# Gate logits computed inside the value matmuls, and routed chunks scaled ahead of the next layer norm

## The chip, the cores and the metric

The program runs on one core of one Trainium2 chip. The metric is device time in microseconds, and smaller is better. The median of three runs of the kernel before is 1293.35 us (1288.67 to 1294.41).

## The reference, cut to what matters

Two layers follow each other over 16 sequences of 512 positions with 128 channels. Each layer normalises its input and adds an attention and a feed-forward branch to it. The edits stand in the first layer of the two, which the code calls `layer0`. It computes, for each sequence:

```
xn  = layernorm(x)
qk  = silu(xn @ wqk + bqk);  q, k = qk * gamma + beta      # two sets of gamma, beta
v   = silu(xn @ wv + bv)
att = causal( 0.5 * (1 + erf(scaled q k' + bias)) )
scores  = sigmoid(xn @ gate')                # 8 experts, 512 x 8
weights = top-2 in the better group of 4, by scores + corr, normalised to sum 1
routed  = relu2(xn @ w1e') @ w2e' @ fc2', weighted by expert   # relu2(r) = max(r,0)^2
shared  = relu2(xn @ up') @ down'
x = x + att @ v + routed + shared
```

The second layer (`layer1`) is causal attention with 16 heads and a feed-forward part with a low-rank adapter chosen by a gate. The diff doesn't touch it.

## The kernel before, in words

Each engine runs one written-out program; semaphores join them. `over_sequences` runs a loop of 18 turns. In turn i three stages work at once: sequence i (`s`) is normalised and transposed, sequence i-1 (`a`, flag `on[1]`) goes through its projections, its gate and its hidden layers, and sequence i-2 (`b`, flag `on[2]`) is routed and summed into the output. So turns 2 to 15 carry all three stages. Turn 1 has no sequence to route, turn 16 none to normalise. An engine never reorders its instructions: the order of the work is that of the lines in each engine's `turn`.

TensorE, one turn (L420 to L490): transpose the expert weights of `b` into PSUM bank BC1 (L428); project qk (L436); hidden chunk 1 (`hidden`, L382); broadcast expert-weight chunk 0 over the partitions (`spread`, L395, into bank BC0 for even chunks, BC1 for odd); the value matmuls into bank X, four tiles of 128 positions (L443); hidden 2; spread 1; the gate matmuls, four tiles of 8 columns into bank BC0 (L454); hidden 3; scores, with spread 2 and 3 and hidden 4 among them; hidden 5 to 8; then the output of `b`, four tiles of 128 positions, each the attention (L410), the shared part (L412) and the routed part (L416), all summed in bank Y. The routed part waits at its first tile for `rh`, the finished routed chunks. After the first tile stand the four transposes of the normalised `s` into bank X (L489). A float32 matmul is issued as two passes, so four tiles are eight instructions in the trace.

VectorE, one turn (L588 to L664): add Y to the residual of the previous turn (L664); statistics of `s` (L595, L601); `uq` (L609); `scaled(b, 0)`; q (L618); `vt`, the value sum with its bias out of bank X (L624); `scaled(b, 1)`; and then a mix of `normalise` (L583, tiles 0, 1 and later 2, 3), `gating` in 14 steps (L505 to L549), `biased` (L572, the scores with their bias out of PSUM) and the last two `scaled`. `scaled(b, c)` (L562) multiplies routed chunk c by its broadcast weight out of BC into `rw`, which has two buffers, chunk c in buffer c % 2.

GpSimd, one turn (L264 to L297): the reciprocal deviation (L269, L270), k (L277), the affine step on the attention (L281), `routed(b, 0)` (L262), v (L293), `routed(b, 1..3)`. `routed(b, c)` multiplies `rw` by the hidden chunk once more into `rh`, so it follows `scaled(b, c)`; `scaled(b, c)` in turn waits for `routed(b, c-2)` to free the buffer.

ScalarE, one turn (L326 to L365): copy the transposed weights (L333), the sigmoid for qk (L340), relu 1 and 2 (L310), the sigmoid of `vt` (L349), squares 1 and 2 (L323), the sigmoid of the gate (L353), relu 3 and 4, squares 3 and 4, relu 5 to 8 (L315), erf (L365).

Of the kernel before, what the change touches and what calls it, by code (L numbers as in the profile page):

```python
# [19 lines left out]
P = 128  # L20
# [22 lines left out]
    ("fc1", D), ("w1", HID), ("w2", HID), ("fc2", D), ("table", 1),  # L43
    ("lora_b", HID),

    ("wqk", D), ("wv", D), ("bqk", 1), ("gamma0", 1), ("gamma1", 1), ("beta0", 1), ("beta1", 1),
    ("bv", S), ("gate", E0), ("corr", NT * E0), ("up", HID), ("down", HID),
]
PARAMS1 = [
    ("wq", D), ("wk", D), ("wv", D), ("wo", D),  # L50
# [61 lines left out]
def layer0(nc, resid, x_d, prm0_d, cst0_d, cst, skew_d, for_layer1, lora_w):  # L112
    with ExitStack() as ctx:
# [112 lines left out]
        gate_ps, gate_ok, hid_ps, relu_ok, hs_ok = sem("gate_ps"), sem("gate_ok"), sem("hid_ps"), sem("relu_ok"), sem("hs_ok")  # L226
# [73 lines left out]
        @block.scalar  # L300
        def _(act):
            def relu(a, g):

                act.wait_ge(hid_ps, 8 * a.i + g)
                src = G[(9 * a.par + g) % 2][:, :]
                if g <= NC:

                    if past(NC * a.i + g - 2):
                        act.wait_ge(hs_ok, NC * a.i + g - 2)
                    nc.scalar.activation(hr[:, g % 2, :], src, ACT.Relu).then_inc(relu_ok, 1)  # L310
                else:
# [12 lines left out]


            def turn(act, s, on):  # L326
                a, b = s.back(1), s.back(2)
                if on[2]:
                    act.wait_ge(wT_ps, b.i + 1)

                    if past(NC * (b.i - 1)):
                        act.wait_ge(bc_ps, NC * (b.i - 1))
                    nc.scalar.activation(wT[:, b.par, :], BC[1][:, 0:S // 2].bitcast(BF16), ACT.Copy  # L333
                                         ).then_inc(wT_ok, 1)
                if on[1]:
                    act.wait_ge(qk_ps, a.i + 1)

                    if past(a.i):
                        act.wait_ge(uq_ok, a.i)
                    nc.scalar.activation(sigq[:, :], G[(9 * a.par) % 2][:, :], ACT.Sigmoid, bias=prm("bqk")  # L340
                                         ).then_inc(sigq_ok, 1)
                    relu(a, 1)
                if on[1]:
                    relu(a, 2)
                    act.wait_ge(vt_ok, a.i + 1)

                    if past(a.i):
                        act.wait_ge(v_ok, a.i)
                    nc.scalar.activation(sigv[:, :], vt[:, :], ACT.Sigmoid).then_inc(sigv_ok, 1)  # L349
                    square(a, 1)  # L350
                    square(a, 2)
                    act.wait_ge(gate_ps, a.i + 1)
                    nc.scalar.activation(gts[:, a.par, :, :], BC[0][:, 0:NT * E0].rearrange("p (t e) -> p t e", e=E0),  # L353
                                         ACT.Sigmoid).then_inc(gate_ok, 1)
                    relu(a, 3)
                    relu(a, 4)
                    square(a, 3)
                    square(a, 4)
                    for g in range(NC + 1, 2 * NC + 1):
                        relu(a, g)  # L360
                    act.wait_ge(z_ok, 3 * (a.i + 1))

                    if past(a.i - 1):
                        act.wait_ge(y_ps, a.i - 1)
                    nc.scalar.activation(att[:, a.par, :], wsc[:, :], ACT.Erf).then_inc(erf_ok, 1)  # L365
            over_sequences(act, turn, 2, 3)

        @block.tensor
        def _(pe):
# [50 lines left out]
            def turn(pe, s, on):  # L420
# [18 lines left out]
                if on[2]:  # L439
                    spread(b, 0)  # L440
                if on[1]:
                    for t in range(NT):
                        mm = pe.matmul(X[:, t * P:(t + 1) * P], xnT[:, a.par, t * P:(t + 1) * P], prm("wv"),  # L443
                                       start=True, stop=True)
                    mm.then_inc(v_ps, 1)
                    hidden(a, 2)
                if on[2]:
                    spread(b, 1)
                if on[1]:

                    if past(NC * (a.i - 1) + 1):
                        pe.wait_ge(rw_ok, NC * (a.i - 1) + 1)
                    for t in range(NT):
                        mm = pe.matmul(BC[0][:, t * E0:(t + 1) * E0], xnT[:, a.par, t * P:(t + 1) * P], prm("gate"),  # L454
                                       start=True, stop=True)
                    mm.then_inc(gate_ps, 1)
                    hidden(a, 3)
                    pe.wait_ge(q_ok, a.i + 1)
                    pe.wait_ge(k_ok, a.i + 1)

                    if past(3 * a.i):
                        pe.wait_ge(z_ok, 3 * a.i)
                    scores(a, 0, Z[0], 0)
                if on[2]:
                    if on[1]:
                        pe.wait_ge(gate_ok, a.i + 1)
                    spread(b, 2)
                if on[1]:
                    scores(a, 1, Z[1], 0)
# [10 lines left out]
                for t in range(NT):  # L480
                    if on[2]:
                        output(b, t)
                    if t == 0 and on[0]:
                        pe.wait_ge(xn_ok, s.i + 1)

                        if past(s.i):
                            pe.wait_ge(vt_ok, s.i)
                        for i in range(NT):
                            mm = pe.transpose(X[:, i * P:(i + 1) * P], xn[:, s.par, i, :], identf)  # L489
                        mm.then_inc(xT_ps, 1)  # L490
# [3 lines left out]
        def _(dve):  # L494
            dve.wait_ge(const_ok, 3)

            def gating(a, k):
# [3 lines left out]
                score, parts = gts[:, a.par, :, :], lambda m: w3[:, :, m * E0:(m + 1) * E0]  # L501
                grp = sfc[:, :, :].rearrange("p t (g e) -> p (t g) e", e=E0 // 2)
                if k == 0:
                    dve.wait_ge(gate_ok, a.i + 1)
# [83 lines left out]
            def turn(dve, s, on):  # L588
# [22 lines left out]
                if on[2]:  # L611
                    scaled(b, 0)
                if on[1]:
                    dve.wait_ge(uq_ok, a.i + 1)
# [5 lines left out]
                    dve.wait_ge(v_ps, a.i + 1)  # L620

                    if past(a.i):
                        dve.wait_ge(v_ok, a.i)
                    nc.vector.tensor_tensor(vt[:, :], X[:, :], prm("bv"), ALU.add).then_inc(vt_ok, 1)  # L624
                if on[2]:
                    scaled(b, 1)

                if on[0]:
                    normalise(s, x, (0, 1))
                if on[1]:  # L630
                    gating(a, 0)
                    biased(a, 0)
                    gating(a, 1)
                if on[0]:
                    normalise(s, x, (2, 3))
                if on[1]:
                    gating(a, 2)
                    gating(a, 3)
                if on[2]:
                    scaled(b, 2)  # L640
                if on[1]:
                    gating(a, 4)
                    biased(a, 1)
                    gating(a, 5)
                if on[2]:
                    scaled(b, 3)
                if on[1]:
                    gating(a, 6)
                    biased(a, 2)
                    gating(a, 7)  # L650
# [712 lines left out]
def layout0(np, v):  # L1363
# [2 lines left out]
    tiled = lambda a, n: np.broadcast_to(np.tile(a, n), (P, n * a.size))  # L1366
    chunks = lambda a: a.reshape(NC, P, -1).transpose(1, 0, 2).reshape(P, -1)
    return pack(np, PARAMS0, {
        "wqk": v["L0_attn_wqk"], "wv": v["L0_attn_wv"], "bqk": col(v["L0_attn_bqk"]),
        "gamma0": col(v["L0_attn_gamma"][0]), "gamma1": col(v["L0_attn_gamma"][1]),  # L1370
        "beta0": col(v["L0_attn_beta"][0]), "beta1": col(v["L0_attn_beta"][1]),
        "bv": tiled(v["L0_attn_bv"], NT), "gate": v["L0_ffn_gate"].T, "corr": tiled(v["L0_ffn_corr_bias"], NT),
        "up": v["L0_ffn_up_w"].T, "down": chunks(v["L0_ffn_down_w"].T),
        "fc1": v["L0_ffn_fc1_w"], "w1": v["L0_ffn_w1"].transpose(2, 0, 1).reshape(LAT, HID),
        "w2": v["L0_ffn_w2"].transpose(1, 0, 2).reshape(LAT, HID), "fc2": v["L0_ffn_fc2_w"].T,
# [64 lines left out]
```

## Time and profile before

| what | value |
|---|---|
| profiled execution, its own time | 1292.53 us |
| its span, first to last instruction | 1290.7 us |
| median of the three runs | 1293.35 us |
| TensorE busy over the span | 1127.7 us, 87% |
| VectorE busy | 776.1 us, 60% |
| ScalarE busy | 592.3 us, 46% |
| GpSimd busy | 506.2 us, 39% |
| granted TensorE clock, mean over the span | 0.939 |

Busy shares are means over a program of two very different halves. The loop of `layer0` runs from about 25 us to about 425 us of the span, so the busy shares of a single turn have to be read from a stretch of their own. A start time in the rows below is microseconds from the span's start, and the second number is how long the line's instructions lasted, from the first start to the last end. Several instructions of one engine may be in flight, so the next line can start before the last has ended; the distance of two starts is the time that the engine's queue needed.

### The profile page before, as it was taken

Reading aid. Unit: us, or ns where it says so; the run is one execution under the profiler, and the core shown is the slowest. Engines: PE = TensorE matmul, PEld = TensorE weight load, DVE = VectorE, ACT = ScalarE, POOL = GpSimd, SP = SyncE. Lnnn points to the kernel's source line nnn. Section 1 sums busy time; section 2 is a strip of 40 time slices with the busy share of each in tenths; the row PEclk is TensorE's granted clock in tenths of the full one; section 3 lists DMA queues with packets and bytes.
Section 4 is the critical chain, followed back from the end, with each engine's and each line's share of the span. In section 5 each row is a group of like instructions: output and inputs, shape, how many; then the busy total and the mean of one; then the engine's idle time right before and its main releaser. Section 6 shows DMA issues by size and latency. Waiting matters only on the chain.

```text
span 1290.7 us, 25466 instructions
## 1 busy us (share of the span) xinstructions
PE 1127.7 (87%) x10270; PEld 675.8 (52%) x10286; DVE 776.1 (60%) x1589; ACT 592.3 (46%) x802; POOL 506.2 (39%) x476
## 2 busy tenths in 40 slices
PE   2999999999998548999999999999999999997764
PEld 1576676676676324445545545545545545543322
DVE  2867767768754318666666755765765765655400
ACT  0534434434432101555555655665565665554361
POOL 0435335335334444542552562462363364350000
PEclk9999999999999769899999999999999999997686
DMA  5000000000000043334534433533533533542112
GB/s 185 17 10 17 9 9 17 9 9 17 1 2 1 22 90 74 82 89 92 122 91 108 109 105 90 126 97 82 125 104 83 118 107 95 102 114 66 35 54 59
DMA packets 83182, 88.53 MB, mean 69 GB/s; under 512 B 11495, under 2 KB 65784, under 8 KB 82936
## 3 DMA queue, kind: packets, MB, share of 16 engines
q1 hardware_dynamic: 68520, 61.58, 21.1%
q10 hardware_dynamic: 14544, 25.32, 5.7%
q8 instruction: 82, 1.34, 0.4%
q14 instruction: 36, 0.29, 0.1%
HBM read 43.28 MB, written 34.41 MB: 60 GB/s over the span
## 4 chain that ended last, share of the span: by engine, by line
PE 41%; DVE 12%; DMA 5%; issue 3%; ACT 2%; POOL 1%; SPq 1%; POOLq 0%; DVEq 0%
PE l_AVB L1098 14%; PE l_MB L1038 7%; DVE l_negmax L1221 6%; PE l_TB L1081 4%; DMA l_Q<-l_mT 3%; PE l_MB L1056 3%; PE l_X L1175 3%; PE l_G L1153 3%; DVE l_negmax L1226 2%; PE l_TB L1056 2%; DVE l_negmax L1223 2%; PE l_G L1167 1%; PE l_X L1144 1%; PE l_G L1124 1%; PE l_G L1126 1%
## 5 line engine op out<-in xcount | busy, mean ns | idle before, releaser
L970 ACT ACTIVATE l_E<-l_TB 128x1024 f32<-128x1024 f32 x310 | 317.7, 1025 | 319.6 <-PE l_TB L1056 319.5
L1221 DVE TENSOR_REDUCE l_negmax<-l_MB 128x2 f32<-128x1024 f32 x124 | 151.7, 1223 | 73.6 <-PE l_MB L1056 72.9
L1098 PE MATMUL l_AVB<-l_E,l_V 128*16 128x512 f32 (+3 forms) x2048 | 179.6, 499 | 2.8 <-ACT l_E L970 2.8
L1223 DVE TENSOR_REDUCE l_negmax<-l_MB 128x2 f32<-128x768 f32 x124 | 118.7, 957 | 78.9 <-PE l_MB L1056 78.9
L1038 PE MATMUL l_MB<-l_K,l_Q 48*128 48x512 bf16 x992 | 123.9, 308 | 38.8 <-DVE l_negmax L1221 12.7
L1226 DVE TENSOR_REDUCE l_negmax<-l_MB 128x4 f32<-128x1024 f32 x62 | 75.9, 1225 | 124.2 <-PE l_MB L1056 124.2
L1081 PE MATMUL l_TB<-l_Q,l_K 51*128 51x512 bf16 x992 | 123.3, 306 | 29.7 <-DMA l_Q<-l_mT 22.9
L908 POOL TENSOR_SCALAR l_mparts<-l_negmax 128x64 bf16<-128x64 f32 x16 | 6.2, 388 | 327.3 <-DVE l_negmax L1226 327.3
L1038 PEld LDWEIGHTS l_MB<-l_K,l_Q 48*128 48x128 bf16 x992 | 33.7, 94 | 168.4 <-DVE l_negmax L1221 80.6
L884 POOL TENSOR_TENSOR l_rope<-l_rope,consts_sb 128x1024 f32<-128x1024 f32 x32 | 75.3, 2353 | 111.5 <-DMA l_rope<-l_rope 111.5
L1098 PEld LDWEIGHTS l_AVB<-l_E,l_V 128*16 128x16 f32 x2048 | 58.3, 105 | 112.0 <-issue 93.6
L262 POOL TENSOR_TENSOR l_rh<-l_rw,l_rr 128x512 f32<-128x512 f32 x64 | 82.8, 1296 | 55.1 <-DVE l_rw L562 55.1
L1056 PE MATMUL l_TB<-l_mask_kq,l_identb 64*128 64x64 bf16 x620 | 95.1, 231 | 0.0
L1056 PE MATMUL l_MB<-l_mask_qk,l_identb 64*128 64x128 bf16 x620 | 94.5, 230 | 0.0
L1056 PE MATMUL l_TB<-l_mask_kq_swap,l_ident_swap 64*128 64x64 bf16 x620 | 92.3, 231 | 0.0
L1056 PE MATMUL l_MB<-l_mask_qk_swap,l_ident_swap 64*128 64x128 bf16 x620 | 91.9, 230 | 0.0
L416 PE MATMUL Y<-l_w2f,l_rh 128*128 128x128 f32 x512 | 69.7, 279 | 18.4 <-POOL l_rh L262 18.4
L1175 PE MATMUL l_X<-params_sb,l_hid 128*128 128x128 f32 x512 | 76.6, 288 | 0.2
L1153 PE MATMUL l_G<-l_xnT,params_sb 128*128 128x512 f32 x128 | 74.3, 665 | 0.0
L416 PEld LDWEIGHTS Y<-l_w2f,l_rh 128*128 128x128 f32 x512 | 62.6, 193 | 21.4 <-POOL l_rh L262 21.4
L664 DVE TENSOR_TENSOR resid<-resid,Y 128x512 f32<-128x512 f32 x16 | 11.0, 687 | 103.8 <-PE Y L416 103.8
L333 ACT ACTIVATE l_wT<-BC 128x512 bf16<-128x512 bf16 x16 | 9.5, 596 | 130.8 <-PE BC L428 130.8
(178 smaller groups left out, 2360.3 us busy)
## 6 DMA issues: line engine op xcount, KB each, us to landing
head_rows<-l_avs ACTq DMA_DIRECT2D x64, 256.0 KB, 2.7
qk_parts<-l_parts SPq DMA_DIRECT2D x32, 384.0 KB, 3.7
l_Q<-qk_parts SPq DMA_DIRECT2D x192, 64.0 KB
l_K<-qk_parts SPq DMA_DIRECT2D x192, 64.0 KB
l_rope<-l_rope SPq DMA_DIRECT2D x64, 128.0 KB, 2.1
resid<-x SPq DMA_DIRECT2D x16, 256.0 KB, 2.8
l_heads<-head_rows SPq DMA_DIRECT2D x16, 256.0 KB, 3.7
l_normed<-recip_rows ACTq DMA_DIRECT2D x16, 256.0 KB, 3.3
```

The source lines that it names most:

```text
L262: nc.gpsimd.tensor_tensor(rh[:, c, :], rw[:, c % 2, :], rr[:, b.par, c, :], ALU.mult).then_inc(rh_ok, 1)
L416: mm = pe.matmul(out, rh[:, c, q], w2f[:, c, :], start=False, stop=(c == NC - 1))
L970: nc.scalar.activation(E[:, j % 2, 1024 * n:1024 * n + 1024], banks[:, :, :].rearrange("p b c -> p (b c)"), ACT.Exp, scale=SCALE).then_inc ...
L1038: pe.matmul(banks[:, h % 2, lo:lo + w], Q[rows, m.par, g, qt * P:w], K[rows, m.par, g, 0:w], start=i < 2, stop=False, skip_group_check=True)
L1056: mm = pe.matmul(out, ident[lanes, :], rhs, start=False, stop=half == 1, skip_group_check=True)
L1081: pe.matmul(banks[:, h % 2, lo:lo + w], K[rows, t.par, g, kb * P:(kb + 1) * P], Q[rows, t.par, g, kb * P:S], start=i < 2, stop=False, skip ...
L1098: mm = pe.matmul(AVB[32 * h:32 * h + VW, kb * P:S], V[:, t.par, kb, 4 * q + h, :], E[:, buf, c:c + w], start=(kb == 0), stop=(kb == NT - 1))
L1153: pe.matmul(G[c % 2][:, :], prm("wi")[:, c * P:(c + 1) * P], xnT[:, :], start=True, stop=False)
L1175: mm = pe.matmul(X[:, i * P:(i + 1) * P], hid[:, c, i * P:(i + 1) * P], prm("wof")[:, c * D:(c + 1) * D], start=(c == 0), stop=(c == NC - 1))
L1221: last = red(negmax[:, m.par, 3, h:h + 2], banks[:, :, :], AX.X, ALU.max, negate=True)
L1223: red(negmax[:, m.par, 2, h:h + 2], banks[:, :, 0:384], AX.X, ALU.max, negate=True)
L1226: last = red(negmax[:, m.par, 1, 4 * j:4 * j + 4].rearrange("p (h b) -> p b h", b=2), banks[:, :, :].rearrange("p b (h n) -> p b h n", n=2 ...
```

## The change

The gate weight becomes eight more columns of the value weight (`wv_gate`, 136 columns). The four gate matmuls into BC0 go; each value matmul has 136 columns. Three tiles of 136 columns go into bank X, the fourth no longer fits there and goes into bank BC1, ahead of spread 1, which uses that bank next. Spread 1 therefore waits for the two readers of the fourth tile, `vt` on VectorE and the gate's sigmoid on ScalarE, and stands behind hidden 3. `vt` becomes two instructions (384 columns from X, 128 from BC1) and moves ahead of q. The gate's sigmoid becomes two instructions (96 and 32 columns), which move ahead of the sigmoid of `vt`. On VectorE `scaled(b, 2)` moves up behind `gating(a, 0)`, `scaled(b, 3)` ahead of `biased(a, 1)`; `normalise` moves down by one place for tiles 0, 1 and behind `gating(a, 4)` for tiles 2, 3.

```diff
# ScalarE
                     relu(a, 2)
                     act.wait_ge(vt_ok, a.i + 1)
+                    nc.scalar.activation(gts[:, a.par, 0:NT - 1, :], value_gate(X, NT - 1)[:, :, D:VG], ACT.Sigmoid
+                                         ).then_inc(gate_ok, 1)
+                    nc.scalar.activation(gts[:, a.par, NT - 1:NT, :], value_gate(BC[1], 1)[:, :, D:VG], ACT.Sigmoid
+                                         ).then_inc(gate_ok, 1)
...
                     square(a, 2)
-                    act.wait_ge(gate_ps, a.i + 1)
-                    nc.scalar.activation(gts[:, a.par, :, :], BC[0][:, 0:NT * E0].rearrange("p (t e) -> p t e", e=E0),
-                                         ACT.Sigmoid).then_inc(gate_ok, 1)
# TensorE
+                    if on[2]:
+                        pe.wait_ge(wT_ok, b.i + 1)
                     for t in range(NT):
-                        mm = pe.matmul(X[:, t * P:(t + 1) * P], xnT[:, a.par, t * P:(t + 1) * P], prm("wv"),
+                        bank, lo = (X, t * VG) if t < NT - 1 else (BC[1], 0)
+                        mm = pe.matmul(bank[:, lo:lo + VG], xnT[:, a.par, t * P:(t + 1) * P], prm("wv_gate"),
                                        start=True, stop=True)
                     mm.then_inc(v_ps, 1)
                     hidden(a, 2)
+                    hidden(a, 3)
                 if on[2]:
+                    if on[1]:
+                        pe.wait_ge(vt_ok, a.i + 1)
+                        pe.wait_ge(gate_ok, 2 * (a.i + 1))
                     spread(b, 1)
                 if on[1]:
-                    if past(NC * (a.i - 1) + 1):
-                        pe.wait_ge(rw_ok, NC * (a.i - 1) + 1)
-                    for t in range(NT):
-                        mm = pe.matmul(BC[0][:, t * E0:(t + 1) * E0], xnT[:, a.par, t * P:(t + 1) * P], prm("gate"),
-                                       start=True, stop=True)
-                    mm.then_inc(gate_ps, 1)
-                    hidden(a, 3)
                     pe.wait_ge(q_ok, a.i + 1)
...
                 if on[2]:
-                    if on[1]:
-                        pe.wait_ge(gate_ok, a.i + 1)
                     spread(b, 2)
...
                         if past(s.i):
-                            pe.wait_ge(vt_ok, s.i)
+                            pe.wait_ge(gate_ok, 2 * s.i)
# VectorE
                     scaled(b, 0)
+                    dve.wait_ge(v_ps, a.i + 1)
...
+                    nc.vector.tensor_tensor(vts[:, 0:NT - 1, :], value_gate(X, NT - 1)[:, :, 0:D], bv[:, 0:NT - 1, :], ALU.add)
+                    nc.vector.tensor_tensor(vts[:, NT - 1:NT, :], value_gate(BC[1], 1)[:, :, 0:D], bv[:, NT - 1:NT, :], ALU.add
+                                            ).then_inc(vt_ok, 1)
                     dve.wait_ge(uq_ok, a.i + 1)
...
                     nc.vector.tensor_scalar(qT[:, :], uq[:, :], prm("gamma0"), prm("beta0"), ALU.mult, ALU.add
                                             ).then_inc(q_ok, 1)
-                    nc.vector.tensor_tensor(vt[:, :], X[:, :], prm("bv"), ALU.add).then_inc(vt_ok, 1)
                     scaled(b, 1)
-                    normalise(s, x, (0, 1))
                     gating(a, 0)
+                    scaled(b, 2)
                     biased(a, 0)
                     gating(a, 1)
-                    normalise(s, x, (2, 3))
+                    normalise(s, x, (0, 1))
                     gating(a, 2)
                     gating(a, 3)
-                    scaled(b, 2)
+                    scaled(b, 3)
+                    biased(a, 1)
                     gating(a, 4)
-                    biased(a, 1)
+                    normalise(s, x, (2, 3))
                     gating(a, 5)
-                    scaled(b, 3)
                     gating(a, 6)
```

The `if on[...]` lines of the VectorE part are left out above; each call keeps the flag of its stage.

## Rows read from the trace of the kernel before

**Rows 1.** One full turn as a stretch: busy time of each engine, then the clock.

```profile
215.78:239.90 24.12, 22.96 (x140) 17.03 (x138) 17.63 (x46) 9.68 (x17) 9.84 (x9) 1.00 0.04 12
```

**Rows 2.** Waits of TensorE, 100 to 360 us: total, times, longest.

```profile
PE Y L416 <- POOL l_rh L262: 12.1, 11, 1.1
```

**Rows 3.** Timeline of TensorE, the same turn: start, length, what, idle before.

```profile
215.78 0.39 PE L428 MATMUL BC<-l_identb,l_w 128*128 128x128 bf16 x4
...
218.00 1.05 PE L443 MATMUL X<-l_params,l_xnT 128*128 128x128 f32 x8
218.89 1.02 PE L382 MATMUL G<-l_xnT,l_params 128*128 128x512 f32 x2
219.75 0.38 PE L395 MATMUL BC<-l_wT,l_selb 128*128 128x512 bf16 x1
219.96 0.95 PE L454 MATMUL BC<-l_params,l_xnT 128*128 128x8 f32 x8
220.77 1.10 PE L382 MATMUL G<-l_xnT,l_params 128*128 128x512 f32 x2
...
228.93 1.06 PE L412 MATMUL Y<-l_params,l_hs 128*128 128x128 f32 x8
231.10 1.16 PE L416 MATMUL Y<-l_w2f,l_rh 128*128 128x128 f32 x8 [1.11 <-POOL l_rh L262]
232.09 0.60 PE L489 MATMUL X<-consts_sb,l_xn 128*128 128x128 f32 x4
...
239.90 0.39 PE L428 MATMUL BC<-l_identb,l_w 128*128 128x128 bf16 x4
```

**Rows 4.** Timeline of GpSimd, the same turn.

```profile
219.31 0.98 POOL L277 TENSOR_SCALAR l_kT<-l_uq,l_params 128x512 f32<-128x512 f32 x1
220.37 1.26 POOL L281 TENSOR_SCALAR l_att<-l_att 128x1280 f32<-128x1280 f32 x1
221.59 1.27 POOL L262 TENSOR_TENSOR l_rh<-l_rw,l_rr 128x512 f32<-128x512 f32 x1
...
224.03 1.28 POOL L262 TENSOR_TENSOR l_rh<-l_rw,l_rr 128x512 f32<-128x512 f32 x1
227.10 1.27 POOL L262 TENSOR_TENSOR l_rh<-l_rw,l_rr 128x512 f32<-128x512 f32 x1 [1.78 <-DVE l_rw L562]
229.66 1.38 POOL L262 TENSOR_TENSOR l_rh<-l_rw,l_rr 128x512 f32<-128x512 f32 x1 [1.29 <-DVE l_rw L562]
```

**Rows 5.** Timeline of VectorE, the same turn.

```profile
219.10 0.54 DVE L618 TENSOR_SCALAR l_qT<-l_uq,l_params 128x512 f32<-128x512 f32 x1
219.56 0.69 DVE L624 TENSOR_TENSOR l_vt<-X,l_params 128x512 f32<-128x512 f32 x1
...
220.77 2.18 DVE L583 TENSOR_SCALAR l_xn<-resid,l_mv,l_rstd 128x128 f32<-128x128 f32 x2
...
224.66 0.70 DVE L509 TENSOR_TENSOR l_pair_sums<-l_sfc 128x24 f32<-128x24 f32 x1
...
225.45 0.59 DVE L583 TENSOR_SCALAR l_xn<-resid,l_mv,l_rstd 128x128 f32<-128x128 f32 x2
...
226.34 0.68 DVE L562 TENSOR_TENSOR l_rw<-l_rr,BC 128x512 f32<-128x512 f32 x1
...
227.03 0.75 DVE L572 SCALAR_TENSOR_TENSOR l_wsc<-Z,l_bias 128x384 f32<-128x384 f32 x2
```

**Rows 6.** One line over the span, min/median/max ns: first gating step, then k.

```profile
L505 DVE TENSOR_TENSOR l_sfc<-l_gts,l_params x16: 246/1267/1269, 39.6 to 391.1; 128x32 f32<-128x32 f32 x16
L277 POOL TENSOR_SCALAR l_kT<-l_uq,l_params x16: 768/976/1073, 34.4 to 387.6; 128x512 f32<-128x512 f32 x16
```

**Rows 7.** Timeline of ScalarE, the same turn.

```profile
219.95 0.60 ACT L310 ACTIVATE l_hr<-G 128x512 f32<-128x512 f32 x1 [1.37 <-PE G L382]
220.44 0.62 ACT L349 ACTIVATE l_sigv<-l_vt 128x512 f32<-128x512 f32 x1
...
222.00 0.19 ACT L353 ACTIVATE l_gts<-BC 128x32 f32<-128x32 f32 x1
```

More of the change, by code:

```diff
@@ L44 @@
     ("lora_b", HID),
-    ("wqk", D), ("wv", D), ("bqk", 1), ("gamma0", 1), ("gamma1", 1), ("beta0", 1), ("beta1", 1),
-    ("bv", S), ("gate", E0), ("corr", NT * E0), ("up", HID), ("down", HID),
+    ("wqk", D), ("wv_gate", D + E0), ("bqk", 1), ("gamma0", 1), ("gamma1", 1), ("beta0", 1), ("beta1", 1),
+    ("bv", S), ("corr", NT * E0), ("up", HID), ("down", HID),
 ]
@@ L225, in layer0 @@
         v_ps, vt_ok, sigv_ok, v_ok = sem("v_ps"), sem("vt_ok"), sem("sigv_ok"), sem("v_ok")
-        gate_ps, gate_ok, hid_ps, relu_ok, hs_ok = sem("gate_ps"), sem("gate_ok"), sem("hid_ps"), sem("relu_ok"), sem("hs_ok")
+        gate_ok, hid_ps, relu_ok, hs_ok = sem("gate_ok"), sem("hid_ps"), sem("relu_ok"), sem("hs_ok")
         wT_ps, wT_ok, bc_ps, rw_ok, rh_ok = sem("wT_ps"), sem("wT_ok"), sem("bc_ps"), sem("rw_ok"), sem("rh_ok")
@@ L232, in layer0, with value_gate @@
         pool_chain = Chain(sem("pool_chain"), 1)
+        VG = D + E0
+        def value_gate(bank, tiles):
+            return bank[:, 0:tiles * VG].rearrange("p (t c) -> p t c", c=VG)
         KB = [(0, 0, 512), (1, 512, 384), (2, 1024, 256), (3, 896, 128)]
@@ L503, in gating @@
                 if k == 0:
-                    dve.wait_ge(gate_ok, a.i + 1)
+                    dve.wait_ge(gate_ok, 2 * (a.i + 1))
                     last = tt(sfc[:, :, :], score, prm("corr").rearrange("p (t e) -> p t e", e=E0), ALU.add)
@@ L613, in turn @@
                 if on[1]:
+                    dve.wait_ge(v_ps, a.i + 1)
+                    if past(a.i):
+                        dve.wait_ge(v_ok, a.i)
+                    bv, vts = (m.rearrange("p (t d) -> p t d", d=D) for m in (prm("bv"), vt[:, :]))
+                    nc.vector.tensor_tensor(vts[:, 0:NT - 1, :], value_gate(X, NT - 1)[:, :, 0:D], bv[:, 0:NT - 1, :], ALU.add)
+                    nc.vector.tensor_tensor(vts[:, NT - 1:NT, :], value_gate(BC[1], 1)[:, :, 0:D], bv[:, NT - 1:NT, :], ALU.add
+                                            ).then_inc(vt_ok, 1)
                     dve.wait_ge(uq_ok, a.i + 1)
@@ L619, in turn @@
                                             ).then_inc(q_ok, 1)
-                    dve.wait_ge(v_ps, a.i + 1)
-                    if past(a.i):
-                        dve.wait_ge(v_ok, a.i)
-                    nc.vector.tensor_tensor(vt[:, :], X[:, :], prm("bv"), ALU.add).then_inc(vt_ok, 1)
                 if on[2]:
                     scaled(b, 1)
-                if on[0]:
-                    normalise(s, x, (0, 1))
                 if on[1]:
                     gating(a, 0)
+                if on[2]:
+                    scaled(b, 2)
+                if on[1]:
                     biased(a, 0)
@@ L639, in turn @@
                 if on[2]:
-                    scaled(b, 2)
-                if on[1]:
-                    gating(a, 4)
-                    biased(a, 1)
-                    gating(a, 5)
-                if on[2]:
                     scaled(b, 3)
                 if on[1]:
+                    biased(a, 1)
+                    gating(a, 4)
+                if on[0]:
+                    normalise(s, x, (2, 3))
+                if on[1]:
+                    gating(a, 5)
                     gating(a, 6)
@@ L1368, in layout0 @@
     return pack(np, PARAMS0, {
-        "wqk": v["L0_attn_wqk"], "wv": v["L0_attn_wv"], "bqk": col(v["L0_attn_bqk"]),
+        "wqk": v["L0_attn_wqk"], "wv_gate": np.concatenate([v["L0_attn_wv"], v["L0_ffn_gate"].T], axis=1), "bqk": col(v["L0_attn_bqk"]),
         "gamma0": col(v["L0_attn_gamma"][0]), "gamma1": col(v["L0_attn_gamma"][1]),
         "beta0": col(v["L0_attn_beta"][0]), "beta1": col(v["L0_attn_beta"][1]),
-        "bv": tiled(v["L0_attn_bv"], NT), "gate": v["L0_ffn_gate"].T, "corr": tiled(v["L0_ffn_corr_bias"], NT),
+        "bv": tiled(v["L0_attn_bv"], NT), "corr": tiled(v["L0_ffn_corr_bias"], NT),
         "up": v["L0_ffn_up_w"].T, "down": chunks(v["L0_ffn_down_w"].T),
```

## The prediction, made before the change was run

> **What bounds the kernel now.** The page's busy shares name TensorE (87%), but they are means over two layers, so I went to the layer that the diff touches and cut out one full turn of its loop, from one transpose of the expert weights to the next: 24.12 us, TensorE busy 22.96 of them at full granted clock, VectorE 17.63, GpSimd 9.84, ScalarE 9.68 [rows 1]. So TensorE is nearly full, and what is left is one hole. The waits of TensorE name it: over 260 us it waits for one thing only, 11 times and once a turn, the routed part L416 for GpSimd's `rh` [rows 2]. The timeline gives its place and its true length. I count from the turn's start, t = 0 at 215.78. L412 starts at t = 13.15 and its eight passes of 128 columns need 0.89 us of queue, as the eight value passes do (218.00 to 218.89), so L416 could start at 14.04; it starts at 15.32 [rows 3]. The hole is 1.28 us. From there to the next turn there are 8.80 us without a wait.
>
> So two paths end together at L416. What is taken from TensorE ahead of L416 is worth nothing alone: the wait grows by as much. The other path is `rh`: GpSimd runs k, the attention step, rh0, v and rh1 one behind the other until t = 9.53, then idles 1.78 us for `rw` 2 and 1.29 us for `rw` 3 and ends rh3 at 15.26 [rows 4]. VectorE makes both late, in two ways: other work stands ahead of `scaled` 2 and 3, and much of that work is itself held up. The two `normalise` instructions at 220.77 take 2.18 us, the same two at 225.45 take 0.59 [rows 5]. L505 takes 0.25 us in its fastest instance and 1.27 in the median [rows 6]. Read against GpSimd: the first two end at 222.95, just behind rh0 (222.86), L509 at 225.36, just behind rh1 (225.31) [rows 4, 5]. While GpSimd runs without a gap, VectorE gets one instruction that works on SBUF alone through per GpSimd instruction; `scaled` and `biased`, with one operand in PSUM, keep their 0.68 to 0.75 us beside it.
>
> **The change part by part.** *TensorE.* The gate's eight passes go: 219.96 to 220.77, 0.81 us of queue. The value passes grow by 8 columns. A pass of 128 columns takes 0.111 us (0.89 / 8) and one of 512 takes 0.43 (218.89 to 219.75 for two) [rows 3], 0.83 ns a column, so 8 x 8 columns are 0.05 us; the bounds are 0, if something other than the columns sets the 0.111, and 0.1. The value matmuls' new wait, for `wT`, costs nothing, as spread 0 ahead of them already has it. Net: 0.76 us less.
>
> *The new wait at spread 1* is for `vt` and both gate sigmoids. Hidden 2 now starts at t = 3.16 instead of 3.11, relu 2 follows 1.06 us behind as before (219.95 against 218.89) at 4.22, and takes 0.49 of ScalarE's queue (to 220.44). `vt` is ready by then: values end at about 3.3, and the pair of 384 and 128 columns from PSUM takes 0.75 us like the pair of `biased` 1 at 227.03 [rows 5], so 4.1. The two sigmoids follow at 4.71; the 32-column one took 0.19 [rows 7] and the 96-column one lies between that and 0.6, nearest to 0.19: ready at 5.1. TensorE comes there, behind hidden 3 (two times 0.86 after 3.16), at 4.88. So it waits 0.2 us (0.1 to 0.6), with the scores, spreads 2 and 3 and all later hidden chunks behind it. Its path to L416 is then 14.04 - 0.81 + 0.05 + 0.2 = 13.5. ScalarE's sigmoid of `vt` now stands behind the two and ends near 5.6; v on GpSimd needs it at 7.0, so that is covered.
>
> *q behind `vt`.* q is issued at about 4.03 instead of 3.32. Before, it ran ahead of k and pushed k from 0.77 to 0.98 us [rows 6]; now k runs alone, 3.53 to 4.30, and q is held to k's end and done by 4.6, before the scores need it (5.3). If q misses that gap it stands behind the attention step's 1.26 us [rows 4], is ready at 5.9, and TensorE's path is 0.6 longer: 14.1.
>
> *`scaled` 2 and 3.* `gating` 0 is issued during rh0 and is held to its end, t = 7.08. Then `scaled` 2 runs at once (spread 2 is done by 6.6, its buffer is freed by rh0 just then) and `rw` 2 is there at 7.8. So GpSimd starts rh2 right behind rh1, one more step of 1.22 us (from 221.59 to 224.03 there are two): 9.47 to 10.74, against 12.59 before. But with GpSimd busy 1.2 us longer, VectorE is held longer too. `biased` 0 ends at 8.3; L509, the first of `gating` 1, is held to the end of rh1 at 9.6 as before; L510, free before, is now held to the end of rh2, 10.8. There GpSimd runs out of work, so L511 and then `normalise` 0, 1, `gating` 2 and 3 run free. Before, `normalise` was issued 0.09 us behind L509's end with L510 and L511 between them, so here it is issued near 10.88. The same four steps stood ahead of `scaled` 2 before, from 225.45 to 226.34, 0.89 us [rows 5]: `scaled` 3 starts at 11.77 (before: 13.13) and ends 0.68 later, rh3 runs from 12.53 (0.08 after, as rh2 did) to 13.80, and L416 starts 0.06 later at 13.86. That is behind TensorE's own 13.5, so the wait stays, at about 0.4 us instead of 1.28.
>
> One row and one rule bear on that step. The row: the second `normalise` at 220.77, issued as soon as the first got through, didn't slip in ahead of rh0, but ended behind it [rows 4, 5]. The Trainium skill, "SBUF — State Buffer", section "Who interferes with whom", says that VectorE and GpSimd share one pair of SBUF ports as a lock for a whole instruction, and that the one that issues first has it. By the rule, L510 and L511 get ahead of rh2 if they are issued first; rival 1 prices that. The trace has it the other way in this turn, by those 2.18 us.
>
> *The next layer norm.* `normalise` 2, 3 now stand behind `gating` 4, which is held to the end of rh3: 13.9, plus 0.59 makes 14.5. The transposes L489 need them 0.99 us after L416 (231.10 to 232.09), at 14.85. Cover: 0.35 us, and it moves with rh3, as both count from its end. `gating` and the erf end up to 1.5 us later; the next turn's start is over 3 us behind them. No DMA is issued, moved or waited for differently; SP's queue is untouched.
>
> *Sum.* A full turn takes 13.86 + 8.80 = 22.66 us, 1.46 less. Fourteen turns have all three stages: 20.4 us. In turn 1 nothing is routed and TensorE's 0.76 stands; in turn 16 nothing is normalised, `rh` comes in time, and 0.76 - 0.2 stands: 1.3 us, an estimate from the full turn's rows. The second layer only starts earlier. The profiled execution took 1292.53 us, 1.8 more than its span and 0.8 under the median of the runs: 1292.5 - 21.7 = 1270.8 us.
>
> **The rivals.** *1. The wait at L416 goes altogether.* If L510 and L511 pass between rh1 and rh2, `scaled` 3 comes up to 1.2 us earlier and TensorE's 13.5 decides: a turn of 22.3, 1.82 less, 1292.5 - 25.5 - 1.3 = 1265.7 us. For it: both are tiny, through within 0.09 us of L509's end where GpSimd idled [rows 5]. Against: the 2.18 us.
>
> *2. q falls behind the attention step.* TensorE's 14.1 decides, a turn of 22.9, 1.2 less: 1274.4 us. For it: only 0.27 us lie between q's issue and k's end, and q must first wait for the wider value matmuls. With one more instruction of VectorE held on the way to `scaled` 3 as well, up to 0.6 more a turn, to 1282.
>
> *3. The gain stays away.* If `scaled` 2 misses 9.5, rh2 starts late and pushes `normalise` and `scaled` 3 as before; with a full GpSimd instruction (1.27) more ahead of rh3 a turn keeps 0.2: 1288 us. Against: `scaled` 2 has 1.7 us to spare.
>
> *4. Slower: spread 1 held by the gate.* TensorE now stands still until ScalarE has read the gate logits, with everything to the end of the turn behind it. Sigmoids ready at t = 5.1 cost 0.2; at the place of the old one (222.19, t = 6.4) TensorE's path would be 14.8; from 6.9 on it passes 15.32, and each 0.1 us more is 1.4 us of time. At 7.5, a whole relu and a square late, that is 0.6 a turn, 1301 us. For it: it is the one new wait on the full engine. Against: ScalarE idles 1.37 us before relu 2 [rows 7], so nothing is queued there but relu 2.
>
> **How the numbers follow.** Forecast 0.60, rival 1 0.15, rival 2 0.14, rival 3 0.07, rival 4 0.04. The likeliest is 1270.8. The range holds the forecast, rival 1 with some spread of the runs (the three lie within 0.45%) and most of rival 2: 1264 to 1280. A change of 0.5%, 6.5 us, is about the least that a measurement here can tell from none. Forecast and rivals 1 and 2 are faster by more than that: 0.89; rival 3 is within it, 0.07; rival 4 slower, 0.04.
>
> **What would show it.** In the changed profile: a turn of 22.7 us; no eight-column pass; the value passes' queue at 0.94; a TensorE wait of about 0.2 at spread 1 for ScalarE, and 0.3 to 0.5 at L416 for `rh`; rh0, v, rh1 and rh2 without a gap, and an idle GpSimd only ahead of rh3; L510 stretched to some 1.2 us, `normalise` 0, 1 down to 0.59. No wait at L489 for `xn`. The prediction is wrong if L489 waits, if GpSimd still idles ahead of rh2, or if spread 1 waits over 0.6.

## The result, and the profile after

The changed kernel took 1269.39 us in the median of five runs (1265.40 to 1276.12), the kernel before 1294.41 in the same comparison. The ratio is 0.9822, 95% interval [0.98, 0.9843]. The forecast was 1270.8, and 0.89 for a gain of more than 0.5%.

A turn of the loop answers to [rows 1]. This is the stretch from one transpose of the expert weights to the next, as before: length, busy time of TensorE, its weight loads, VectorE, ScalarE and GpSimd, granted clock, DMA share, GB/s.

```profile
202.18:224.63 22.45, 22.26 (x132) 16.09 (x131) 17.07 (x47) 9.74 (x18) 9.56 (x9) 1.00 0.04 12
```

22.45 us instead of 24.12, with TensorE busy in 22.26 of them; eight instructions are gone (140 to 132). The timeline of TensorE in this turn answers to [rows 3]; the lines are start, length, what. Line numbers have moved: L453 is the value matmul, L389 `hidden`, L402 `spread`, L419 the shared part, L423 the routed part, L493 the transposes.

```profile
202.18 0.39 PE L435 MATMUL BC<-l_identb,l_w 128*128 128x128 bf16 x4
...
204.39 0.86 PE L453 MATMUL X<-l_params,l_xnT 128*128 128x136 f32 x6
205.09 0.39 PE L453 MATMUL BC<-l_params,l_xnT 128*128 128x136 f32 x2
205.32 1.88 PE L389 MATMUL G<-l_xnT,l_params 128*128 128x512 f32 x4
207.23 0.38 PE L402 MATMUL BC<-l_wT,l_selb 128*128 128x512 bf16 x1
...
214.66 1.06 PE L419 MATMUL Y<-l_params,l_hs 128*128 128x128 f32 x8
215.82 1.16 PE L423 MATMUL Y<-l_w2f,l_rh 128*128 128x128 f32 x8
216.82 0.60 PE L493 MATMUL X<-consts_sb,l_xn 128*128 128x128 f32 x4
...
224.63 0.39 PE L435 MATMUL BC<-l_identb,l_w 128*128 128x128 bf16 x4
```

Neither of the two waits that are left is marked here. The profile counts TensorE as idle only from the end that it gives the last matmul, and that end lies beyond the matmul's time in the queue: hidden 3's last pass lasts 0.59 us and takes 0.43 of the queue. What is then left of the two waits (0.03 and 0.11 us) is too short to be printed. So they are read from the starts. Hidden 2 and 3 need 4 x 0.43 us from 205.32, so spread 1 could start at 207.04 and starts at 207.23: 0.19. L419's eight passes need 0.89 from 214.66, so L423 could start at 215.55 and starts at 215.82: 0.27, instead of 1.28. At L493 nothing waits: it follows L423 by 1.00.

GpSimd and VectorE in the same turn answer to [rows 4, 5]. L283 is k, L287 the attention step, L268 `routed`; on VectorE L630 is q, L509 is the first gating step, L513 to L515 are the next, L566 is `scaled`, L587 `normalise`.

```profile
205.71 0.77 POOL L283 TENSOR_SCALAR l_kT<-l_uq,l_params 128x512 f32<-128x512 f32 x1
206.56 1.31 POOL L287 TENSOR_SCALAR l_att<-l_att 128x1280 f32<-128x1280 f32 x1
207.84 1.27 POOL L268 TENSOR_TENSOR l_rh<-l_rw,l_rr 128x512 f32<-128x512 f32 x1
...
210.31 2.50 POOL L268 TENSOR_TENSOR l_rh<-l_rw,l_rr 128x512 f32<-128x512 f32 x2
214.50 1.27 POOL L268 TENSOR_TENSOR l_rh<-l_rw,l_rr 128x512 f32<-128x512 f32 x1 [1.69 <-DVE l_rw L566]
```

```profile
206.19 0.57 DVE L630 TENSOR_SCALAR l_qT<-l_uq,l_params 128x512 f32<-128x512 f32 x1
...
208.25 0.92 DVE L509 TENSOR_TENSOR l_sfc<-l_gts,l_params 128x32 f32<-128x32 f32 x1
209.22 0.69 DVE L566 TENSOR_TENSOR l_rw<-l_rr,BC 128x512 f32<-128x512 f32 x1
...
210.43 1.19 DVE L513 TENSOR_TENSOR l_pair_sums<-l_sfc 128x24 f32<-128x24 f32 x1
211.54 1.31 DVE L514 TENSOR_TENSOR l_pair_sums<-l_sfc 128x16 f32<-128x16 f32 x1
212.77 0.16 DVE L515 TENSOR_TENSOR l_pair_sums<-l_sfc 128x8 f32<-128x8 f32 x1
212.85 0.59 DVE L587 TENSOR_SCALAR l_xn<-resid,l_mv,l_rstd 128x128 f32<-128x128 f32 x2
...
213.74 0.68 DVE L566 TENSOR_TENSOR l_rw<-l_rr,BC 128x512 f32<-128x512 f32 x1
```

rh1 and rh2 stand in one line (x2, 2.50): no gap between them, where there was one of 1.78 us. Only ahead of rh3 does GpSimd still idle. L514 lasts 1.31 us and ends at 212.85, just behind rh2 (212.81), and the two `normalise` behind it take 0.59 instead of 2.18. The new order has not removed the hold. It has moved it from `normalise` to L513 and L514, while `scaled` 2 has passed ahead of them; L509, the L505 of before, is still held, for 0.92 us instead of 1.27.

### The profile page after: what moved, and what is told of

The parts are those of the page before. It is cut to its first block, busy times and chain, and to the rows that moved or that the text cites. A ratio compares the mean times of both kernels' runs of the same rounds, so it can differ in the third digit from the quotient of the medians.

```text
span 1274.3 us, 25227 instructions
## 1 busy us (share of the span) xinstructions
PE 1119.3 (88%) x10142; PEld 662.2 (52%) x10158; DVE 769.6 (60%) x1605; ACT 593.4 (47%) x818; POOL 502.4 (39%) x476
## 3 DMA queue, kind: packets, MB, share of 16 engines
q8 instruction: 81, 1.33, 0.4%
## 4 chain that ended last, share of the span: by engine, by line
PE 36%; DVE 11%; DMA 9%; POOL 4%; issue 4%; ACT 2%; SPq 2%; POOLq 0%; DVEq 0%
PE l_AVB L1105 12%; PE l_MB L1045 6%; DVE l_negmax L1228 5%; PE l_TB L1088 3%; DMA l_Q<-l_mT 3%; PE l_MB L1063 3%; PE l_X L1182 2%; PE l_G L1160 2%; DMA l_K<-qk_parts 2%; DMA qk_parts<-l_parts 2%; DVE l_negmax L1233 2%; PE l_TB L1063 2%; DVE l_negmax L1230 2%; PE l_G L1174 1%; PE l_X L1151 1%
## 5 line engine op out<-in xcount | busy, mean ns | idle before, releaser
L268 POOL TENSOR_TENSOR l_rh<-l_rw,l_rr 128x512 f32<-128x512 f32 x64 | 81.0, 1277 | 32.4 <-DVE l_rw L566 32.4
L423 PE MATMUL Y<-l_w2f,l_rh 128*128 128x128 f32 x512 | 69.5, 279 | 4.4 <-POOL l_rh L268 3.3
L1182 PEld LDWEIGHTS l_X<-params_sb,l_hid 128*128 128x128 f32 x512 | 63.1, 191 | 11.0 <-issue 7.9
L419 PE MATMUL Y<-l_params,l_hs 128*128 128x128 f32 x512 | 68.5, 276 | 0.0
L275 POOL TENSOR_SCALAR l_rstd<-l_mv 128x4 f32<-128x4 f32 x16 | 3.7, 231 | 160.0 <-DVE l_mv L605 160.0
```

What stands on the lines that cost most here:

```text
L268: nc.gpsimd.tensor_tensor(rh[:, c, :], rw[:, c % 2, :], rr[:, b.par, c, :], ALU.mult).then_inc(rh_ok, 1)
L1182: mm = pe.matmul(X[:, i * P:(i + 1) * P], hid[:, c, i * P:(i + 1) * P], prm("wof")[:, c * D:(c + 1) * D], start=(c == 0), stop=(c == NC - 1))
```

## The experiments

Two explanations stood against each other. Theory A is that of the prediction: two paths meet at the routed output matmuls, and which VectorE instructions are held behind GpSimd's sets the longer one. Theory B is the simple one: TensorE is nearly full, so the gain is its smaller work, and the order adds to it. Times of a turn are from its start, t = 0 at the transposes of the expert weights.

**Only the matmul part.** VectorE's order put back, the rest of the change kept. In the diffs of VectorE's order the `if on[...]` lines are left out.

```diff
                     scaled(b, 1)
+                    normalise(s, x, (0, 1))
                     gating(a, 0)
-                    scaled(b, 2)
                     biased(a, 0)
                     gating(a, 1)
-                    normalise(s, x, (0, 1))
+                    normalise(s, x, (2, 3))
                     gating(a, 2)
                     gating(a, 3)
-                    scaled(b, 3)
-                    biased(a, 1)
+                    scaled(b, 2)
                     gating(a, 4)
-                    normalise(s, x, (2, 3))
+                    biased(a, 1)
                     gating(a, 5)
+                    scaled(b, 3)
```

> The changed kernel with VectorE's order of normalise, gating, biased and scaled 1 to 3 put back to that of before; the merged value matmuls, the two gate sigmoids and vt ahead of q stay. Theory A (two paths meet at the routed output matmuls; the path through rh sets the end and depends on which VectorE instructions are held behind GpSimd's): scaled 1 now starts about 1.1 us later than in the kernel before, so the two normalise, L509 and what follows are each held one GpSimd instruction later; scaled 2 near t = 11.2 (before 10.6), scaled 3 near 13.8 (13.1), routed matmuls near 15.9 (15.3): a turn of about 24.7 us instead of 24.12, in all about 1300 us, slower than before, although TensorE has 0.76 us less to do. Theory B (the gain comes from TensorE's smaller work, the order only adds to it): 0.76 us in each of 16 turns, about 1282 us.

Measured: 1305.71 us, ratio 1.0101 [1.0073, 1.0129]: slower than before. VectorE and then TensorE in a turn that starts at 121.01:

```profile
127.07 2.17 DVE L587 TENSOR_SCALAR l_xn<-resid,l_mv,l_rstd 128x128 f32<-128x128 f32 x2
129.17 1.28 DVE L509 TENSOR_TENSOR l_sfc<-l_gts,l_params 128x32 f32<-128x32 f32 x1
...
132.12 0.68 DVE L566 TENSOR_TENSOR l_rw<-l_rr,BC 128x512 f32<-128x512 f32 x1
...
134.70 0.68 DVE L566 TENSOR_TENSOR l_rw<-l_rr,BC 128x512 f32<-128x512 f32 x1
```

```profile
136.89 1.16 PE L423 MATMUL Y<-l_w2f,l_rh 128*128 128x128 f32 x8 [2.26 <-POOL l_rh L268]
...
139.14 1.92 PE L419 MATMUL Y<-l_params,l_hs 128*128 128x128 f32 x8
140.85 1.50 PE L423 MATMUL Y<-l_w2f,l_rh 128*128 128x128 f32 x8
```

`scaled` 2 at t = 11.1, `scaled` 3 at 13.7, L423 at 15.9, as theory A had them; the wait has doubled, to 2.26 us as the profile prints it (1.11 before) and 2.4 from the starts (1.28 before). The total is 6 us above the expected 1300, and the last two lines show why: behind that wait L419's eight passes take 1.71 us instead of 0.89 and L423's 1.33. Over those 1.71 us the granted clock is 0.50, the lower of its two levels, 1.2 GHz instead of 2.4. Stretches of this turn and of the next, clock in the third column from the end:

```profile
138.32:142.18 3.86, 3.86 (x22) 3.86 (x21) 1.33 (x6) 0.00 (x0) 0.00 (x0) 0.56 0.00 0
...
163.19:171.99 8.80, 8.80 (x78) 8.79 (x79) 2.59 (x11) 0.46 (x1) 0.00 (x0) 1.00 0.01 2
```

After the same wait (2.25 us) the next turn keeps the full clock. Of the turns 3 to 15 seven take 24.65 to 24.68 us, which is theory A's 24.7, and six take 26.29 to 26.31. The half speed costs 6 x 1.64 = 9.8 us in this profile; the second turn begins 1.2 us earlier than in the profile of before and the last turn is 1.6 us shorter, which gives part of it back.

**Only the order.** The kernel before with VectorE's order of the change, from `scaled(b, 1)` to `gating(a, 5)`; the gate matmuls, one gate sigmoid and `vt` as before:

```diff
                     scaled(b, 1)
-                    normalise(s, x, (0, 1))
                     gating(a, 0)
+                    scaled(b, 2)
                     biased(a, 0)
                     gating(a, 1)
-                    normalise(s, x, (2, 3))
+                    normalise(s, x, (0, 1))
                     gating(a, 2)
                     gating(a, 3)
-                    scaled(b, 2)
+                    scaled(b, 3)
+                    biased(a, 1)
                     gating(a, 4)
-                    biased(a, 1)
+                    normalise(s, x, (2, 3))
                     gating(a, 5)
-                    scaled(b, 3)
```

> The kernel before with only VectorE's order of normalise, gating, biased and scaled 2 and 3 taken from the change; gate matmuls, sigmoids and vt as before. Theory A: scaled 3 near t = 11.8 and rh done near 13.8, so TensorE's own path (14.04) decides: the wait at the routed matmuls falls from 1.28 to under 0.1 us, a turn of 22.85, in all about 1276 us, some 18 of the 25 us. Theory B (parts add up): 25 minus the matmuls' 12 leaves 13, about 1281 us.

Measured: 1270.28 us, ratio 0.9824 [0.9791, 0.9858], not to be told from the whole change. TensorE in a turn that starts at 205.08:

```profile
218.22 1.06 PE L412 MATMUL Y<-l_params,l_hs 128*128 128x128 f32 x8
219.11 1.06 PE L416 MATMUL Y<-l_w2f,l_rh 128*128 128x128 f32 x8
```

0.89 us apart: the wait is gone and L416 starts at t = 14.03, TensorE's own path (14.04 in the prediction). A turn takes 22.74, where theory A expected 22.85: the transposes follow L416 by 0.89 us when it hasn't waited and by 0.99 when it has. The total is 6 us under theory A's 1276. Of that the turns explain 1.5; the rest lies outside them, in the profile in the first and the last turn and in the second layer. So the order alone takes 1.37 of the 1.67 us a turn, and the rest of the change the other 0.3. In the total the two kernels can't be told apart, though turns 2 to 16 differ by 4.7 us (336.4 against 341.1); the second layer's spread, below, covers that. Theory B falls with these two runs: one half of the change alone loses 1.0%, the other gains 1.8%.

**`scaled` 3 further up.**

```diff
                     biased(a, 0)
+                if on[2]:
+                    scaled(b, 3)
+                if on[1]:
                     gating(a, 1)
...
                     gating(a, 3)
-                if on[2]:
-                    scaled(b, 3)
                 if on[1]:
                     biased(a, 1)
```

> The changed kernel with scaled 3 moved up from behind gating 3 to right behind biased 0, so that no VectorE instruction on SBUF alone stands between rh0 and scaled 3. Theory A: scaled 3 waits only for rh1 to free its buffer and runs at t = 9.45, rh3 follows rh2 without a gap and ends near 11.9; the wait at the routed matmuls (0.27 in the changed kernel) goes, they start at 13.4, the turn falls from 22.45 to 22.2, some 3.5 us less in all: about 1266 us. The held gating instructions then wait behind rh2 and rh3, and normalise 2, 3 end near 14.2, close to the transposes at 14.4. Rival: the next layer norm becomes late and TensorE waits at the transposes instead, same time as the changed kernel or more, 1269 to 1275 us.

Measured: 1261.87 us, ratio 0.9763 [0.9735, 0.9791]. GpSimd, VectorE and TensorE in a turn that starts at 199.55:

```profile
207.66 3.73 POOL L268 TENSOR_TENSOR l_rh<-l_rw,l_rr 128x512 f32<-128x512 f32 x3
```

```profile
209.04 0.69 DVE L566 TENSOR_TENSOR l_rw<-l_rr,BC 128x512 f32<-128x512 f32 x1 [1.17 <-POOL l_rh L268]
...
213.09 0.60 DVE L587 TENSOR_SCALAR l_xn<-resid,l_mv,l_rstd 128x128 f32<-128x128 f32 x2
```

```profile
212.03 1.06 PE L419 MATMUL Y<-l_params,l_hs 128*128 128x128 f32 x8
212.92 1.06 PE L423 MATMUL Y<-l_w2f,l_rh 128*128 128x128 f32 x8
213.81 0.60 PE L493 MATMUL X<-consts_sb,l_xn 128*128 128x128 f32 x4
```

All three `routed` now run in one piece, and L423 follows L419 without a wait at t = 13.37. The last `normalise` ends at 213.69, 0.12 us ahead of the transposes: the cover that the prediction priced at 0.35 has shrunk and still holds. A turn takes 22.07, 0.37 less than the change (0.25 expected): the wait of 0.27, and 0.1 of L423's first tile, whose weight load now runs under L419's last pass instead of behind the wait.

**The gate's sigmoids at their old place.**

```diff
                     act.wait_ge(vt_ok, a.i + 1)
-                    nc.scalar.activation(gts[:, a.par, 0:NT - 1, :], value_gate(X, NT - 1)[:, :, D:VG], ACT.Sigmoid
-                                         ).then_inc(gate_ok, 1)
-                    nc.scalar.activation(gts[:, a.par, NT - 1:NT, :], value_gate(BC[1], 1)[:, :, D:VG], ACT.Sigmoid
-                                         ).then_inc(gate_ok, 1)
...
                     square(a, 2)
+                    nc.scalar.activation(gts[:, a.par, 0:NT - 1, :], value_gate(X, NT - 1)[:, :, D:VG], ACT.Sigmoid
+                                         ).then_inc(gate_ok, 1)
+                    nc.scalar.activation(gts[:, a.par, NT - 1:NT, :], value_gate(BC[1], 1)[:, :, D:VG], ACT.Sigmoid
+                                         ).then_inc(gate_ok, 1)
```

> The changed kernel with the two gate sigmoids put back behind the sigmoid of vt and squares 1 and 2 on ScalarE. Theory A: spread 1 then waits to t = 6.45 instead of 5.05; TensorE's path to the routed matmuls becomes 14.8 and passes rh, so a turn takes about 23.6 us, 1.1 more than the changed kernel's 22.45, in all about 1285 us; no wait is left at the routed matmuls. Rival: the hold at spread 1 only eats up the wait at the routed matmuls and is otherwise covered, 1269 to 1273 us.

Measured: 1284.78 us, ratio 0.9949 [0.9933, 0.9965]; a turn takes 23.62. ScalarE's second gate sigmoid and then TensorE in a turn that starts at 187.59:

```profile
193.91 0.18 ACT L360 ACTIVATE l_gts<-BC 128x8 f32<-128x8 f32 x1
```

```profile
194.18 0.38 PE L402 MATMUL BC<-l_wT,l_selb 128*128 128x512 bf16 x1 [1.58 <-issue]
...
201.61 1.06 PE L419 MATMUL Y<-l_params,l_hs 128*128 128x128 f32 x8
202.51 1.06 PE L423 MATMUL Y<-l_w2f,l_rh 128*128 128x128 f32 x8
```

Spread 1 starts at t = 6.59 and L423 at 14.92 with no wait for `rh`. This is rival 4's mechanism at the point for which the prediction gave 14.8: two ScalarE instructions 1.5 us later take back 1.17 us a turn. The profile puts the wait down to "issue", although the edit leaves only ScalarE as its cause and the second sigmoid ends 0.1 us ahead of spread 1.

**Both waits out of the way.** `scaled` 3 as above, spread 1 behind the first scores, all `normalise` together:

```diff
# TensorE
                     hidden(a, 3)
-                if on[2]:
-                    if on[1]:
-                        pe.wait_ge(vt_ok, a.i + 1)
-                        pe.wait_ge(gate_ok, 2 * (a.i + 1))
-                    spread(b, 1)
                 if on[1]:
...
                     scores(a, 0, Z[0], 0)
                 if on[2]:
+                    if on[1]:
+                        pe.wait_ge(vt_ok, a.i + 1)
+                        pe.wait_ge(gate_ok, 2 * (a.i + 1))
+                    spread(b, 1)
# VectorE
                     gating(a, 1)
                 if on[0]:
-                    normalise(s, x, (0, 1))
+                    normalise(s, x, (0, 1, 2, 3))
...
                     gating(a, 4)
-                if on[0]:
-                    normalise(s, x, (2, 3))
```

> The kernel with scaled 3 ahead of gating 1, and two edits more: spread 1 moves behind the first scores, so that the gate's sigmoids are read long before TensorE comes to it, and all four normalise stand together behind gating 1, ahead of biased 1. Theory A: the 0.19 us wait at spread 1 goes and nothing takes its place; q is done at t = 4.6 and the scores start at 4.86; a turn of 21.9 instead of 22.07, about 2.7 us less, 1259 us. Rival: the transposes then wait for normalise, or the scores for q, and the turn stays at 22.05, 1262 us.

Measured: 1262.0 us (1256.92 to 1265.90), ratio 0.9756 [0.9729, 0.9784]. The turn is the expected one, 21.88, and no wait of TensorE between 100 and 340 us is left in the profile. The total isn't told apart from the kernel with only `scaled` 3 moved. One reason shows in the profiles. In the last turn TensorE waits 2.9 us for `rh`; half-speed passes follow here and not there, and the last addition begins 17.5 us after the turn's start here and 15.9 there. L419 in that turn, here and then with only `scaled` 3 moved:

```profile
383.85 1.83 PE L419 MATMUL Y<-l_params,l_hs 128*128 128x128 f32 x8
```

```profile
384.52 1.06 PE L419 MATMUL Y<-l_params,l_hs 128*128 128x128 f32 x8
```

The second turn and turn 16, 0.2 us longer each here, take back a little more.

**The change once more.**

> The changed kernel once more, for the part behind layer0, which is the same code in all kernels here. In the first profile of the changed kernel it took 875 us from the last addition of layer0 to the end of the span, in the kernel before 865. If that is the spread of single executions, this profile shows 862 to 870 and the median is again near 1269; if the change has lengthened the second layer, it shows 875 again.

Measured: 1267.97 us, ratio 0.9802 [0.9772, 0.9833]; from the end of the last addition of `layer0` (399.0) to the end of the span (1267.3) 868.3 us, against 874.8 in the first profile (399.5 to 1274.3). The same code in the other profiles takes 859.5 to 867.8. So the second layer isn't lengthened by the change; it varies by more than 10 us between executions, and the first profile of the change, that of its 1276.12 us run, had a long one.

**GpSimd idle while VectorE gates.**

```diff
-                pool.wait_ge(rw_ok, NC * b.i + c + 1)
+                pool.wait_ge(rw_ok, NC * b.i + (4 if c == 2 else c + 1))
```

> The changed kernel with one wait changed on GpSimd: routed 2 starts only when scaled 3 is done, so GpSimd idles behind rh1. The VectorE instructions and their order are the same. Theory A (L514 is held by rh2): L514 takes 0.17 us instead of 1.31, scaled 3 comes up from t = 11.56 to about 10.4, and rh2 and rh3 follow it back to back from 11.1 to 13.6, so the routed matmuls start near 13.7 and a turn stays near 22.5 us. Rival (L514's 1.3 us has its cause on VectorE): L514 stays at 1.3, scaled 3 at 11.56, rh3 ends near 14.85 and a turn takes 23.7 us.

Measured: 1270.61 us in one run. VectorE and GpSimd in a turn that starts at 203.39:

```profile
211.63 1.21 DVE L513 TENSOR_TENSOR l_pair_sums<-l_sfc 128x24 f32<-128x24 f32 x1
212.76 0.17 DVE L514 TENSOR_TENSOR l_pair_sums<-l_sfc 128x16 f32<-128x16 f32 x1
...
213.82 0.68 DVE L566 TENSOR_TENSOR l_rw<-l_rr,BC 128x512 f32<-128x512 f32 x1
```

```profile
214.58 2.50 POOL L268 TENSOR_TENSOR l_rh<-l_rw,l_rr 128x512 f32<-128x512 f32 x2 [1.78 <-DVE l_rw L566]
```

L514, the same instruction in the same place, takes 0.17 us instead of 1.31 when rh2 isn't running, and L513, with rh1 beside it, keeps its 1.21. `scaled` 3 comes up to t = 10.43, L423 starts at 13.74 and a turn takes 22.53. So the hold is GpSimd's. What VectorE gains by its absence, rh3 loses again, as it stands behind the later rh2.

The Trainium skill, "SBUF — State Buffer", section "Who interferes with whom", says that a VectorE instruction with two SBUF inputs contends with a GpSimd instruction that reads SBUF, and that the second to issue is blocked completely. The traces agree: L514 has two such inputs, 1.31 us beside rh2 and 0.17 without. Which of the two issues first can't be read here: in turns 2 to 16 of the change L514's start lies within 0.02 us of rh2's.

| kernel | `scaled` 3, t | wait at the routed part | turn | median, us | ratio |
|---|---|---|---|---|---|
| before | 13.13 | 1.28 | 24.11 | 1291.2 to 1294.4 | 1 |
| change | 11.56 | 0.27 | 22.44 | 1268.0, 1269.4 | 0.9802, 0.9822 |
| matmul part only | 13.69 | 2.4 | 24.7 or 26.3 | 1305.7 | 1.0101 |
| order only | 11.69 | 0 | 22.74 | 1270.3 | 0.9824 |
| `scaled` 3 further up | 9.49 | 0 | 22.07 | 1261.9 | 0.9763 |
| sigmoids late | 11.55 | 0 | 23.62 | 1284.8 | 0.9949 |
| both waits away | 9.50 | 0 | 21.88 | 1262.0 | 0.9756 |
| GpSimd idle | 10.43 | 0.38 | 22.53 | 1270.6, one run | none |

The medians of before are those of the three comparisons (1294.41, 1291.22 and 1291.85); the waits are read from the starts.

## Why the prediction was right, and where it missed

*The bound.* Two paths meeting at the routed part: shown, by the two halves of the change. The half with less work for TensorE alone lost 1.0%, and the order alone took away the whole 1.28 us wait.

*TensorE's work.* The value passes take 0.93 us (204.39 to 205.32), 0.94 foretold; the gate's passes are gone. Spread 1 waits 0.19, 0.2 foretold, with relu 2 and the sigmoids on ScalarE where they were put:

```profile
206.38 0.60 ACT L316 ACTIVATE l_hr<-G 128x512 f32<-128x512 f32 x1 [1.40 <-PE G L389]
206.87 0.18 ACT L352 ACTIVATE l_gts<-X 128x24 f32<-128x24 f32 x1
206.94 0.18 ACT L354 ACTIVATE l_gts<-BC 128x8 f32<-128x8 f32 x1
```

The rows also show a slip ahead of the result: the two sigmoids have 24 and 8 columns (three tiles and one of 8 experts), not 96 and 32. At 0.18 us each, and 0.07 apart in the queue, the gate was ready at t = 4.94 and not 5.1; spread 1 started at 5.05.

*q behind `vt`.* It took the gap between k and the attention step, as the forecast had it and rival 2 doubted: it ends at 206.76, t = 4.58, where 4.6 was foretold. This move was not run by itself; what it gives GpSimd shows in k's 0.77 us.

*`scaled` 2 and 3.* The steps come in the order that was foretold, each a little earlier: `scaled` 2 at t = 7.04 (7.1), rh1 and rh2 without a gap, `scaled` 3 at 11.56 (11.77), L423 at 13.64 (13.86), after a wait of 0.27 (0.4). Two terms of the chain were mis-sized, by 0.13 and 0.08 us. The prediction saw that k would run alone, 0.77 us instead of 0.98 (205.71 in the timeline above), and yet took rh0, v and rh1 at their old times. Some of these 0.21 us go again, as the attention step takes 1.31 us instead of 1.26 with q beside its start; the step held to rh2's end gets through at 10.67 instead of 10.8. And the prediction put `normalise` 0.08 us behind that end, as in the kernel before, where two free steps stood between; here only L515 does, and `normalise` starts as L514 ends (both 212.85). Together that is the 0.21 us: a turn of 22.45 instead of 22.66.

*The next layer norm* was on time; the transposes waited for nothing in the turns read here.

*The sum.* From turn 3 to turn 15 the loop took 292.0 us instead of 313.5, 21.5 less. The prediction's 1.46 a turn would make 19.0. Turn 2 gave 1.76 and turn 16 0.82 (0.56 foretold). Turn 1, from the first transposes to the next turn, gave 1.24 (0.76 foretold), 16.67 us instead of 17.91. That is chance in good part: the second profile of the same kernel has 17.51 for it, and the kernel with only the new order, whose gate matmuls and sigmoid are those of before, 16.68. The passes of turn 1 run at half speed at first (in the kernel before the eight value passes take 1.71 us of queue, 34.24 to 35.95), and what differs is when that ends. The value matmuls of turn 1 in the kernel before and in the one with only the new order, 5.5 and 5.1 us after its first transposes:

```profile
34.24 1.92 PE L443 MATMUL X<-l_params,l_xnT 128*128 128x128 f32 x8
```

```profile
33.93 1.05 PE L443 MATMUL X<-l_params,l_xnT 128*128 128x128 f32 x8
```

The parts make 25.3 in all, 24.5 with turn 1 of the second profile, against 21.7 foretold, and the medians differ by 25.0. So the forecast of 1270.8 lies nearer to the measured median than its parts do: it started from a profiled execution 1.9 us under the median that the comparison gave, and that difference and the gain that it didn't see offset each other in part, by luck.

*The rivals.* The wait at the routed part did not go (rival 1), since L514 was held; it went as soon as `scaled` 3 stood ahead of L513. On that step the prediction says that the trace has it the other way than the rule it quotes from the Trainium skill ("SBUF — State Buffer", "Who interferes with whom"). That is more than its row shows: in the trace of before, rh0 starts at 221.59 and the second `normalise` at 221.62, so VectorE's wasn't the first there. Rivals 2 and 3 fell with q in its gap and `scaled` 2 at 7.04. Rival 4 did not happen, but its price held when it was forced.

## What to carry to other kernels

Where two paths end at the same instruction, less work on the busy engine buys nothing until the other path is shortened, and a half of a change can lose what the whole gains. When two engines can hold each other, look for the instructions that last several times their fastest instance, compare their ends with the other engine's, and put the work that feeds the bound ahead of them; the held ones then wait where nobody needs them. A wait that is shorter than the last matmul's tail is in no list of waits, and a longer one is listed too short: read it from the distance of starts.

## What the runs showed of the hardware that was not expected

A wait on TensorE cost more than its length. In the kernel with only the matmul part the profile gives it 2.24 to 2.26 us of idle time in each of turns 3 to 15; in six of the thirteen the granted clock then fell from its upper level, 2.4 GHz, to its lower, 1.2 GHz (0.56 on average over 3.86 us of the turn shown), for 1.64 us a turn, and in the seven others it stayed at 1.00. The last turn, with its wait of 2.9 us, goes either way too (above), for the same kernel also: 18.2 us from its start to the end of its last addition in the first profile of the change, 16.6 in the second. With waits of 1.1 us, in the kernel before, the clock was 1.00 from 70 to 330 us. What decides between the two was not tested.
